# Reordering the first graph's stacks, the relu layers and the context product in a graph network with attention on one core

## The diff under test

Five things change together.

- Graph 0's first key and query stacks are copied head by head (32 DMAs of one head), all issued by the sync engine, with one semaphore for each head. Before, they were 8 DMAs of four heads, the four for the keys issued by the sync engine and the four for the queries by ScalarE.
- In the plans of graph 0, H1 and H2 run one half of the features to its end and then the other; before, both halves advanced chunk by chunk.
- Graph 1's AX starts at pair 6 of iteration -1, its H1 at pair 12, and pairs 13 to 15 are empty; x is split earlier in the iterations -2 and -1.
- Every pair begins with the context product and the transposed reciprocals (PV_LAG is 11 instead of 9), and the special order of the last iterations is gone.
- Eighteen transposes of the identity run on TensorE ahead of the first jobs.

```diff
-    13: [(2, H1, 0, 1), (2, H1 + 1, 0, 1), (2, H1, 1, 2), (2, H1 + 1, 1, 2)],
+    13: [(2, H1, 0, 1), (2, H1, 1, 2), (2, H1 + 1, 0, 2)],
     14: [(2, S2, 0, 1), (2, S2 + 1, 0, 1), (2, S2, 1, 2), (2, S2 + 1, 1, 2)],
-    15: [(2, H2, 0, 2), (2, H2 + 1, 0, 2)],
+    15: [(2, H2, 0, 4)],
 }
 SECOND = {
-    0: [(1, H2, 2, 4), (1, H2 + 1, 2, 4)],
+    0: [(1, H2 + 1, 0, 4)],
...
     5: [(1, X_T, 0, 1), (1, X_T + 1, 0, 1)],
-    6: [(2, ADJ_T + 2, 0, 1)],
+    6: [(2, AX, 0, 2)],
     7: [(1, K0, 0, 1), (1, Q0, 0, 1)],
-    8: [(1, V, 0, 1), (1, V + 1, 0, 1)],
-    9: [(1, K1, 0, 1), (2, ADJ_T + 3, 0, 1)],
-    10: [(2, AX, 0, 2)],
-    11: [(2, AX, 2, 4)],
-    12: [(2, AX + 1, 0, 2)],
-    13: [(2, AX + 1, 2, 4)],
-    14: [(2, H1, 0, 1), (2, H1 + 1, 0, 1)],
-    15: [(2, H1, 1, 2), (2, H1 + 1, 1, 2)],
+    8: [(1, V, 0, 1), (2, ADJ_T + 2, 0, 1), (1, V + 1, 0, 1)],
+    9: [(2, ADJ_T + 3, 0, 1), (1, K1, 0, 1)],
+    10: [(2, AX, 2, 4), (2, AX + 1, 0, 1)],
+    11: [(2, AX + 1, 1, 4)],
+    12: [(2, H1, 0, 1), (2, H1 + 1, 0, 1), (2, H1, 1, 2), (2, H1 + 1, 1, 2)],
 }
+WARM = {(-2, 8): 18}
-RINV_LAG, PV_LAG, CTX_LAG, WO_LAG, Y2_LAG, STATS2_LAG, NORM2_LAG = 7, 9, 11, 13, 15, 15, 17
+RINV_LAG, PV_LAG, CTX_LAG, WO_LAG, Y2_LAG, STATS2_LAG, NORM2_LAG = 7, 11, 11, 13, 15, 15, 17
 SPLIT_X_SLOTS, LO_OF_X_SLOTS = (2, 4), (4, 5, 6, 7)
+EARLY_SPLIT_X_SLOTS, EARLY_LO_OF_X_SLOTS = (0, 1), (0, 1, 2, 3)
...
# sync engine, at the head of iteration -1
+            def first_stacks():
+                for h in range(GROUP):
+                    for t, j in (("k", K0), ("q", Q0)):
+                        if h == 0:
+                            sp.wait_ge(job_done, ended[0, j])
+                        for term in range(TERMS):
+                            part = qk[t][term % 2 if t == "q" else term // 2]
+                            sp.dma_start(stack[t][DH * term:DH * (term + 1), h, :].bitcast(F32),
+                                         part[h:P:GROUP, 0, :].bitcast(F32)).then_inc(first_stack_ready[h], 16)
...
-                stack_group(b, 0, "k")
-                stack_group(b, 0, "q")
+                if b < 0:
+                    first_stacks()
+                else:
+                    stack_group(b, 0, "k")
+                    stack_group(b, 0, "q")
                 load_x(b)
...
# TensorE
+            def keep_warm(b, n):
+                if n and b >= BIASES_AT:
+                    pe.wait_ge(b_ready, 1)
+                for _ in range(n):
+                    pe.transpose(b_ps[:, 0:P], ident[:], ident[:])
...
-                if i % (SLOTS // GROUPS) == 0:
-                    pe.wait_ge(stack_ready[g], due(graph, 16 * STACK_DMAS, 16 * STACK_DMAS))
+                if starting(graph) and i < GROUP:
+                    pe.wait_ge(first_stack_ready[i], 16 * STACK_DMAS)
+                elif i % (SLOTS // GROUPS) == 0 and (n := stacked(graph, g, 1)) is not None:
+                    pe.wait_ge(stack_ready[g], n)
...
-                    if b >= B - 1:
-                        scores(b, first)
-                        turn(b, first)
-                        scores(b, second)
-                        out_product(b, second)
-                        turn(b, second)
-                        context(b, second)
-                        turn_reciprocals(b, second)
-                    else:
-                        turn(b, first)
-                        out_product(b, second)
-                        turn(b, second)
-                        context(b, second)
-                        turn_reciprocals(b, second)
-                        scores(b, first)
-                        scores(b, second)
+                    context(b, second)
+                    turn_reciprocals(b, second)
+                    turn(b, first)
+                    out_product(b, second)
+                    turn(b, second)
+                    scores(b, first)
+                    scores(b, second)
+                    keep_warm((b, p), WARM.get((b, p), 0))
...
# ScalarE
-                    if (-1, Q0) in [(b, j) for _, j in jobs_in(b, p)]:
-                        stack_first_queries()
...
# VectorE: the order of the other iterations now holds for the last ones too
-                    if b >= B - 1:
-                        mask_scores(b, first)
-                        copy_turned(b, first)
-                        mask_scores(b, second)
-                        copy_reciprocals(b, second)
...
+                    copy_reciprocals(b, second)
+                    residual2(b, second)
+                    normalise_context(b, second)
+                    moments2(b, second)
+                    copy_turned(b, first)
+                    variance2(b, second)
+                    normalise2(b, second)
+                    mask_scores(b, first)
+                    mask_scores(b, second)
```

More of the change, by code:

```diff
@@ L214, in gcn_attention_kernel @@
         stack_ready = [sem(f"stack_ready{g}") for g in range(GROUPS)]
+        first_stack_ready = [sem(f"first_stack_ready{h}") for h in range(GROUP)]
         v_ready = [sem(f"v_ready{g}") for g in range(GROUPS)]
@@ L306, in bank_for, with stacked @@
             return w_ps[j] if k is None else job_ps[k]
+        def stacked(graph, g, count):
+            b, off = graph
+            n = 16 * STACK_DMAS * (b + off + count - (g == 0))
+            return None if n <= 0 else n
         def by_vector(g, slot):
@@ L375, in stack_group @@
             def stack_group(b, g, t):
-                if exists((b, 1)) and not (starting((b, 1)) and (g, t) == (0, "q")):
+                if exists((b, 1)):
                     sp.wait_ge(job_done, finished((b, 1), {"k": (K0, K1), "q": (Q0, Q1)}[t][g]))
@@ L709, in job @@
                     t = "q" if j in (Q0, Q1) else "k"
-                    if (n := due(graph, 16 * STACK_DMAS, 0)) is not None:
+                    if (n := stacked(graph, g, 0)) is not None:
                         act.wait_ge(stack_ready[g], n)
+                    elif g == 0 and not starting(graph):
+                        for h in range(GROUP):
+                            act.wait_ge(first_stack_ready[h], 16 * STACK_DMAS)
                     act.activation(qk[t][0][:, g, :], bank, ACT.Identity,
@@ L716, in job @@
                     act.activation(split_target(j)[0], bank, ACT.Copy).then_inc(job_hi, 1)
[L718 to L723, removed]
             def split_x(b, k):
@@ L741, in iteration @@
                     for i in (2 * p, 2 * p + 1):
-                        if i in SPLIT_X_SLOTS:
-                            split_x(b, SPLIT_X_SLOTS.index(i))
+                        slots = EARLY_SPLIT_X_SLOTS if b < 0 else SPLIT_X_SLOTS
+                        if i in slots:
+                            split_x(b, slots.index(i))
                     for graph, j in jobs_in(b, p):
                         job(graph, j)
-                    if (-1, Q0) in [(b, j) for _, j in jobs_in(b, p)]:
-                        stack_first_queries()
                     for layer in range(3):
@@ L1105, in iteration @@
                     for i in (2 * p, 2 * p + 1):
-                        if i in LO_OF_X_SLOTS:
-                            lo_of_x(b, LO_OF_X_SLOTS.index(i))
+                        slots = EARLY_LO_OF_X_SLOTS if b < 0 else LO_OF_X_SLOTS
+                        if i in slots:
+                            lo_of_x(b, slots.index(i))
                         if i in X_WITH_BIAS_SLOTS and b > -2:
```

## The computation

```python
def gnn(x, adj, W1, b1, W2, b2, W3, b3):
    x = relu(adj @ (x @ W1) + b1)
    x = relu(adj @ (x @ W2) + b2)
    return adj @ (x @ W3) + b3

def attention(x, adj, Wq, bq, Wk, bk, Wv, bv, Wo, bo):
    q, k, v = heads(x @ Wq.T + bq), heads(x @ Wk.T + bk), heads(x @ Wv.T + bv)
    scores = einsum('bhqd,bhkd->bhqk', q, k) * 32 ** -0.5
    attn = softmax(scores * (adj + adj)[:, None], axis=-1)
    return merge(attn @ v) @ Wo.T + bo

x = layernorm(x + gnn(x, adj, ...))          # x: (16, 512, 256), adj: (16, 512, 512)
x = layernorm(x + attention(x, adj, ...))
```

## The kernel as it stood

| | |
|---|---|
| median of 3 runs | 1200.71 us (1200.48 to 1201.79) |
| the profiled execution's own time | 1201.78 us |
| its span | 1199.6 us |
| mean granted clock of TensorE | 0.991 |
| TensorE (PE) busy | 1165.0 us, 97% |
| VectorE (DVE) busy | 934.4 us, 78% |
| ScalarE (ACT) busy | 770.5 us, 64% |
| GpSimd (POOL) busy | 349.4 us, 29% |
| chain of work that ended last | PE 92%, DMA 3%, DVE 3% |

### Profiler output for the unedited kernel

One profiled execution on the slowest core, in us unless ns is written; L12 is line 12 of the kernel. 1 busy time (PEld: TensorE's weight loads), 2 busy tenths in 40 slices (PEclk: granted clock), 3 DMA queues, 4 the chain that ended last, 5 costly groups with the idle time before them and its releaser, 6 DMA issues.

```text
span 1199.6 us, 29997 instructions
## 1 busy us (share of the span) xinstructions
PE 1165.0 (97%) x10706; PEld 1005.5 (84%) x10706; DVE 934.4 (78%) x2615; ACT 770.5 (64%) x1756; POOL 349.4 (29%) x906
## 2 busy tenths in 40 slices
PE   7889999999999999999999999999999999999887
PEld 5769888888888889888888888888888888988765
DVE  4558787887978788687887878788787887877777
ACT  3346666766666667666666666676666676665664
POOL 3213141422414233141322314233141322313131
PEclk9989999999999999999999999999999999999999
DMA  7293947558385655938557395655938556474760
GB/s 215 29 148 61 176 66 136 108 76 168 54 171 85 84 143 74 173 59 160 94 75 159 54 180 77 107 126 76 174 51 167 95 75 150 68 123 67 115 98 19
DMA packets 93169, 129.99 MB, mean 108 GB/s; under 512 B 7384, under 2 KB 44384, under 8 KB 93024
## 3 DMA queue, kind: packets, MB, share of 16 engines
q1 hardware_dynamic: 92448, 127.04, 59.9%
q10 hardware_dynamic: 576, 1.05, 0.6%
HBM read 44.18 MB, written 8.39 MB: 44 GB/s over the span
## 4 chain that ended last, share of the span: by engine, by line
PE 92%; DMA 3%; DVE 3%; issue 1%; ACT 1%; SPq 0%; POOL 0%; ACTq 0%; POOLq 0%; DVEq 0%
PE job L451 36%; PE turn L582 18%; PE ctx_ps L608 10%; PE score L564 9%; PE job L520 8%; PE ctx_ps L636 5%; PE ctx_ps L619 3%; DMA q_stack<-q_l 2%; PE job L499 2%; PE job L536 1%; DVE probs L801 1%; DMA adj_in<-in_adj 0%; SPq L384 0%; DVE probsT L814 0%; DVE hids_l L922 0%
## 5 line engine op out<-in xcount | busy, mean ns | idle before, releaser
L694 ACT ACTIVATE probs<-probs,shift 128x512 f32<-128x512 f32 x512 | 366.0, 719 | 54.8 <-POOL shift L1048 54.4
L801 DVE CUSTOM_DVE_ANT_0 probs<-score,mask 128x512 f32<-128x512 f32 x512 | 332.8, 685 | 75.6 <-PE score L564 72.5
L1048 POOL TENSOR_SCALAR shift<-rowmax 128x1 f32<-128x1 f32 x512 | 109.8, 215 | 685.3 <-DVE rowmax L801 683.8
L582 PE MATMUL turn<-ident,probs 128*128 128x128 f32 x2048 | 281.3, 273 | 2.9 <-ACT probsT L682 0.8
L682 ACT ACTIVATE probsT<-turn 128x512 f32<-128x512 f32 x376 | 221.6, 589 | 74.0 <-PE turn L582 73.9
L582 PEld LDWEIGHTS turn<-ident,probs 128*128 128x128 f32 x2048 | 239.5, 141 | 32.8 <-issue 5.6
L564 PE MATMUL score<-k_stack,q_stack 128*128 128x512 f32 x512 | 187.4, 442 | 10.6 <-DMA q_stack<-q_l 9.4
L608 PE MATMUL ctx_ps<-probsT,v_use 128*32 128x128 f32 x4096 | 138.5, 276 | 0.0
L608 PEld LDWEIGHTS ctx_ps<-probsT,v_use 128*32 128x32 f32 x4096 | 104.2, 110 | 21.8 <-issue 21.8
L716 ACT ACTIVATE prod_h<-job 128x512 fp32r<-128x512 f32 x96 | 57.6, 600 | 99.7 <-PE job L520 54.2
L694 ACT ACTIVATION_READ_ACCUMULATOR probs<-probs,shift 128x1 f32 x512 | 99.7, 195 | 0.0
(11 more groups left out here) (114 smaller groups left out, 2423.6 us busy)
## 6 DMA issues: line engine op xcount, KB each, us to landing
mask<-in_adj SPq DMA_DIRECT2D x64, 256.0 KB, 4.9
k_stack<-k_h SPq DMA_DIRECT2D x64, 256.0 KB, 5.6
k_stack<-k_l SPq DMA_DIRECT2D x64, 256.0 KB, 7.4
q_stack<-q_h SPq DMA_DIRECT2D x62, 256.0 KB, 8.5
q_stack<-q_l SPq DMA_DIRECT2D x62, 256.0 KB, 10.3
adj_in<-in_adj SPq DMA_DIRECT2D x15, 1024.0 KB, 15.7
x_in<-in_x SPq DMA_DIRECT2D x16, 512.0 KB, 14.8
v_use<-v_new SPq DMA_DIRECT2D x32, 256.0 KB, 13.6
```

What stands on the lines that cost most here:

```text
L582: last = pe.transpose(turn_ps[k % 2][:, c * P:(c + 1) * P], probs[:, ring, c * P:(c + 1) * P], ident[:])
L694: act.activation(ring, ring, ACT.Exp, bias=shift[:, k % 8:k % 8 + 1], scale=SCORE_SCALE, accum_out=rowsum[:, step % 2, h:h + 1]).then_inc( ...
L801: dve.tensor_tensor_reduce(probs[:, soft(b, i), :], score_ps[i % 2][:], mask[:, t, :], 1.0, float(np.finfo(np.float32).min), ALU.mult, ALU ...
L1048: pool.tensor_scalar(shift[:, h:h + 1], rowmax[:, h:h + 1], -SCORE_SCALE, None, ALU.mult).then_inc(shift_ready, 1)
```

## On the chip

The edit cost 0.8% of the run time.

The changed kernel took 1210.37 us (median of 4, 1208.73 to 1211.06) against 1200.6 us before (median of 4): ratio 1.008, 95% interval 1.0062 to 1.0097. It is slower by about 10 us, above the range of 1190 to 1201 us that was forecast.

A forecast was written before the change was run, and what follows sets the result against it. The prediction took TensorE to bound the kernel, with gains only in idle or half-clock stretches at the two ends. It summed 1200.7 - 1.0 - 2.5 - 2.0 + 0.5 = 1195.7 us, range 1190 to 1201.

The forecast's parts named there:

- The context product is the same work, 0 in the middle: Middle of the kernel: moving the context product to the front of the next pair was claimed to change nothing, 0 us.
- Relu halves and warm-up give back 1.0 us: Front, stretch from 20 us: splitting relu layers, with warm-up transposes, was to win back 1.0 of 2.07 us idle.
- Copies by head move the wait to the fourth score, 2.5 us won: Graph 0's first scores: most of the wait moves to the fourth, near 76 us; about a pair's work done earlier, 2.5 us.
- The end wins 2.0 and loses 0.5: Last graph: scores behind transposes and out product fill about 2 of 3.25 us idle; VectorE's new drain order costs 0.5.
- x behind the 32 copies stops ScalarE: Rival, graph 2's x near 75 us: ScalarE stalls, losing 8 us or so more than won, 1204 us; slower given 0.12.

## Review

### Why the prediction was wrong

**Main cause.** The context product was moved out of the one pair in which it was needed as cover. By the traces this cost 11.9 us in the middle, more than the whole loss of 9.8 us; the front and the end together won 2.6 us of span. The K0 product of the next graph (its first projection), in pair 10 of every iteration, needs the transposed x split by ScalarE and VectorE; its first half is there 3.5 us after the first transpose. With the context product and its reciprocals (about 1.25 us of TensorE's time) between them, K0 found its operand ready; with the lag at 11 slots instead of 9 the context falls into the odd pairs, K0 comes early, and TensorE waits. It costs 0.86 us in each iteration, 71.57 us to 72.43 us: 11.9 us from graph 0's seventh score to graph 14's third. The context part alone, put into the kernel before, makes the same 72.43 us; with the lag at 9 in the middle the changed kernel took 1202.88 instead of 1210.37 us, and this wait was gone. With graph 0's stacks also copied as before it took 1200.07 us, as much as the kernel before.

**"The context product is the same work, 0 in the middle": the step that failed.** It is the same work, and TensorE had been busy 69.98 of 70 us. But a full engine does not show that its order is free. It shows that every wait is covered, and says nothing of how thinly. Here the slack was 0.7 us, and 1.25 us were moved away: the 0.54 us that TensorE now stands idle are the difference. It could be read in the timeline of the kernel before: the split of the first half of x ends near 183.9 us (half of a 1.28 us pair behind 183.20 us), and the K0 product starts at 184.56 us, 0.7 us behind it.

**"Relu halves and warm-up give back 1.0 us": about right in size, and then lost.** The last tile of graph 0's first residual started at 42.81 us before and at 41.31 us after, 1.5 us earlier. Most of this is the warm-up's: without the 18 transposes it started at 42.47 us. But the next stretch ran at a lower clock: 0.63 and 0.52 granted from 44 to 52 us, where it had been 1.00 and 0.63. TensorE's work ahead of the first score ended at 67.1 us before and at 67.3 us after. The clock of this stretch is not the same in every execution: two kernels with the same front, that with the lag at 9 in the middle and that with the old order in the last iterations too, were granted 0.72 and 0.85 in the one profile and 1.00 and 1.00 in the other, and graph 0's seventh score started at 83.5 us and at 82.2 us. So differences of about 1 us at the front, read from one profile each, are uncertain.

**"Copies by head move the wait to the fourth score, 2.5 us won": right in mechanism, wrong in sign.** The 32 copies left at 0.64 us each, from 53.66 to 74.2 us, and the fourth score waited 4.59 us for the last of them, to 75.7 us; 75 and 76 us had been forecast. But it is a loss. With the lag at 9 in the middle, the old copies take 1200.07 us and those by head 1202.88 us, all else equal: 2.8 us. The wait before the fourth score drops TensorE to the lower clock just as the 5.82 us before the first did in the kernel before (0.50 granted), and here it is paid behind the last stacks. With the other parts of the change in place the old copies bring the lower clock earlier, after a wait of 2.4 us (0.57 granted from 60 to 64 us). TensorE had time to lose there: it still waited 1.7 us for the stacks, and was at full clock (1.00) behind them. The whole front was forecast to win 3.5 us; graph 0's seventh score starts 0.7 us later than before.

**"The end wins 2.0 and loses 0.5": the right sign, and more was won.** From graph 14's third score to the end it was 124.3 us, and is 121.1 us: 3.2 us won, where 1.5 us had been forecast. The wait before the last graph's first score fell from 3.54 us to 1.05 us, near the 2 us that were counted. The 0.5 us for VectorE's new order did not come: TensorE's waits for the context that VectorE normalises fell from 3.0 us to 0.9 us. With the old order and lag in the last iterations, and the lag at 9 before them, the kernel took 1204.18 us, against 1202.88 us with the common order. The context part alone brought this stretch to 116.0 us, although the K0 wait of one iteration stands in it. The changed kernel gives 5 us back in one stop of 4.28 us, with half-clock time behind it. Without the 18 warm-up transposes the stop shrinks to 1.25 us, the stretch to 116.0 us and the time to 1206.86 us.

**"x behind the 32 copies stops ScalarE": it happened, at no cost to the end.** x left at 74.27 us instead of 55.82 us, and ScalarE stood for it. Its timeline in the changed kernel (start us, us, operation, [idle before, releaser]):

```profile
78.65 0.63 ACT L751 ACTIVATE xs_h<-x_in 128x512 fp32r<-128x512 f32 x1 [5.82 <-DMA x_in<-in_x]
```

TensorE was then held by the fourth score's stacks or busy at the lower clock; from the fourth score's start to 100 us no further wait of TensorE is listed, and the 0.7 us by which the fifth score was late were still 0.7 us at the eleventh.

The sum by rows of the two traces: 0.7 us lost up to graph 0's seventh score, 11.9 us lost up to graph 14's third, 3.2 us won to the end: 9.3 us of span, but for rounding.

### What to carry to other kernels

Before work is moved on an engine that is always busy, look for each consumer it stood in front of, and read the slack between that consumer's operand and its start; a lag changed from 9 to 11 in a cycle of four slots also changes which pair the work falls into. A wait that is moved to a later instruction is not gone, and the half clock behind it moves too (5.82 us before the first score became 4.59 us before the fourth); low clock is cheap where the engine has a later wait to come, and is paid in full where it has none. Look at the end of a long run apart from its middle: here it hid an 8 us gain and a 5 us loss in a net of 3.

### What the runs showed of the hardware

- TensorE can stop with no semaphore to wait for: 4.28 us between the 30th and the 31st instruction of one product, 4.0 us at the same product with the lag at 9 in the middle, 1.25 us at another instruction without the warm-up. That it waited for its own instructions is likely and not shown: each time it went on 1.2 to 1.8 us after the end of a packet on the queue of kind "instruction". The Trainium skill, "Runtime: NRT & Kernel Launch", section "Instruction fetch mechanics", says that instructions are refilled in 16 KiB blocks by a DMA queue of the sequencer, and that the cost of crossing a block is "mostly hidden". The trace agrees with the size of the block (88 packets, 1.44 MB on this queue). If the stops are such crossings, the cost is hidden here in all of the changed kernel but its last graph.
- A copy inside SBUF took the sync engine about 0.64 us to issue whether it moved one head (64 KB, 32 of them in 20.5 us) or four (in the kernel before, 1.32 us for two). Four times as many copies cost four times the issue.
- With the copies by head and lag 9 in the middle, after a wait of 4.56 us TensorE's products ran at the lower of its two clocks (0.51 granted from 76 to 80 us), and after one of 2.4 us, with the old copies, too (0.57 from 60 to 64 us); after one of 1.7 us in the same kernel they did not (1.00 from 68 to 76 us).
